# Context rows turned on VectorE in 32x32 squares, by way of DRAM, in place of transposes on TensorE

## The edit

From the thirteenth step on, the rows are no longer transposed by TensorE. VectorE transposes each 32x32 square in place of the whole (two instructions of 128x256 a step, into `squares`), nine and ten steps ahead. For each unit of three steps SyncE stores the squares to DRAM in four pieces, one for each 32 partitions, so that the squares of one column block land behind one another, and fetches the turned unit into `cT_in` once they have landed. ScalarE and the low part read `cT_in` in SBUF. The low part of the transposed rows is made by GpSimd in even steps and by VectorE in odd ones; GpSimd's low part of the rows is made two steps ahead. The context is loaded in four buffers of three steps, 128 partitions wide, of which the last 32 are zeroed at the start; the loads of three weights of the last block are issued after the first block's transfers.

```diff
+Q = 32
+NR = P // Q
+UJ = 3
+UC = 2 * UJ
+NU = B * SC // UC
...
+        squares = [sb(f"squares{i}", [P, DC * NR, UC, Q]) for i in range(2)]
+        cT_in = [sb(f"cT_in{i}", [P, DC * NR, UC, Q]) for i in range(2)]
...
+        def by_hand(p, j):
+            return isinstance(p, int) and p == 0 and j < 4 * UJ
+        def turned_rows(j):
+            c = 2 * (j % UJ)
+            return cT_in[j // UJ % 2][:, :, c:c + 2, :].rearrange("p n c s -> p c n s")
+        def squared(t, j):
+            return t[:, j % 2].rearrange("p c k (m s) -> p c (k m) s", m=NR)
...
+            def load_next(p, u):
+                sp.wait_ge(clo_done, p * JP + u * UJ - JP + 2 * UJ)
+                load_rows(p * 2 + (u + 1) // 2, (u + 1) % 4, slice(0, UC), ctx_loaded[(u + 1) % 4])
...
+            def store_turned(p, u):
+                sp.wait_ge(turned, p * JP + u * UJ - 3 * UJ)
+                to = dram["ctxT"][p * 4 + u].rearrange("(n c) m s -> c n m s", c=Q)
+                for m in range(NR):
+                    if m >= 2:
+                        sp.wait_ge(lo_done[m % 2], p * (JP // 2) + (u * UJ - UJ + 1 - m % 2) // 2)
+                    sp.dma_start(to[:, :, m], squares[u % 2][m * Q:(m + 1) * Q].rearrange("p n c s -> p n (c s)")).then_inc(stored, 16)
+            def fetch_turned(p, u):
+                sp.wait_ge(stored, p * 256 + u * 64 - 192)
+                sp.dma_start(cT_in[u % 2][:, :, :, :].rearrange("p (k m) c s -> p k (m c s)", k=DC),
+                             dram["ctxT"][p * 4 + u].rearrange("(k p) m s -> p k (m s)", p=P)).then_inc(fetched[u % 2], 16)
+            with sp.Fori(1, NP - 1) as p:
+                for u in range(4):
+                    load_next(p, u)
+                    store_turned(p, u)
+                    fetch_turned(p, u)
...
-            with sp.Fori(1, NP) as p:
-                for h in range(2):
-                    done = p * JP + (h + 1) * NJ - JP
-                    sp.wait_ge(clo_done, done)
-                    sp.wait_ge(t_done, done)
-                    load_batch(sp, ctx_in[h], dram["ctx_2048"][p * 2 + h], ctx_loaded[h])
...
         def _(pool):
+            def context_low(p, j):
+                p, j = p + j // JP, j % JP
+                pool.wait_ge(hi_done, p * JP + j + 1)
+                if isinstance(p, int) and p == 1 and j == 0:
+                    pool.wait_ge(lo_done[0], JP // 2)
+                nc.gpsimd.tensor_tensor(squared(cT_lo, j), turned_rows(j), squared(cT_hi, j), ALU.subtract).then_inc(lo_done[0], 1)
             def body(p, first, last):
                 for j in range(JP):
-                    row_low(p, j)
+                    if (j + AHEAD_T) % 2 == 0 and not (last and j + AHEAD_T >= JP) and not (first and j + AHEAD_T < JP):
+                        context_low(p, j + AHEAD_T)
+                    if not (last and j + AHEAD_K >= JP):
+                        row_low(p, j + AHEAD_K)
...
-                    if not (last and j + AHEAD_T >= JP):
+                    if by_hand(p, j + AHEAD_T):
                         transpose_context(p, j + AHEAD_T)
...
+                if by_hand(p, j):
+                    nc.scalar.activation(cT_hi[:, j % 2], t_view(j), ACT.Copy).then_inc(hi_done, 1)
+                else:
+                    nc.scalar.activation(squared(cT_hi, j), turned_rows(j), ACT.Copy).then_inc(hi_done, 1)
...
+            def turn_squares(p, j):
+                p, j = p + j // JP, j % JP
+                u, c = j // UJ, 2 * (j % UJ)
+                wait_context(dve, p, j)
+                if j % UJ == 0 and not (isinstance(p, int) and p * 4 + u < 6):
+                    dve.wait_ge(stored, p * 256 + u * 64 - 320)
+                for i in range(2):
+                    last = nc.vector.transpose(squares[u % 2][:, :, c + i, :],
+                                               ctx_in[u][:, c + i, :].rearrange("p (n s) -> p n s", s=Q))
+                last.then_inc(turned, 1)
...
-                    if not (last and j + AHEAD_T >= JP):
+                    if by_hand(p, j + AHEAD_T) or (j + AHEAD_T) % 2 and not (last and j + AHEAD_T >= JP):
                         context_low(p, j + AHEAD_T)
...
+                    for n in {0: (9,), 1: (9, 10)}.get(j % UJ, ()):
+                        if not (last and j + n >= JP) and not by_hand(p, j + n):
+                            turn_squares(p, j + n)
+            for u in range(4):
+                nc.vector.memset(ctx_in[u][P - Q:P, :, :], 0.0).then_inc(row_pad, 1)
...
+        dram["ctxT"] = nc.dram_tensor("ctxT", (NU, D, NR, UC * Q), F32, kind="Internal").ap()
...
-            mem["ctx_first"] = [first.enter_context(nc.sbuf_tensor(f"ctx_first{h}", [SP_, SC, D], F32)) for h in range(2)]
+            mem["ctx_first"] = [first.enter_context(nc.sbuf_tensor(f"ctx_first{u}", [P, UC, D], F32)) for u in range(4)]
```

More of the change, by code:

```diff
@@ L81, in linear_attention @@
         w_loaded = [sem(f"w_loaded{i}") for i in range(5)]
-        first_part = [sem(f"first_part{m}") for m in range(2)]
+        first_part, row_pad = sem("first_part"), sem("row_pad_zeroed")
+        turned, stored = sem("squares_turned"), sem("ctxT_stored")
+        fetched = [sem(f"ctxT_fetched{i}") for i in range(2)]
         bg_loaded = sem("bg_loaded")
@@ L90, in linear_attention @@
         ctx_in = mem["ctx_first"]
-        cT_hi, cT_lo = sb("cT_hi", [P, 2, 2, DC, SP_], F32R), sb("cT_lo", [P, 2, 2, DC, SP_], F32R)
+        cT_hi, cT_lo = sb("cT_hi", [P, 2, 2, DC, P], F32R), sb("cT_lo", [P, 2, 2, DC, P], F32R)
+        squares = [sb(f"squares{i}", [P, DC * NR, UC, Q]) for i in range(2)]
+        cT_in = [sb(f"cT_in{i}", [P, DC * NR, UC, Q]) for i in range(2)]
         ek = sb("ek", [SP_, 2, 2, D])
@@ L113, in t_view, with k_view @@
         def t_view(J):
-            return ps_t[J % 2][:, 0:4 * SP_].rearrange("p (c k s) -> p c k s", c=2, k=DC)
-        def k_view(J):
-            return ps_k[J % 2][0:SP_, :].rearrange("p (c d) -> p c d", c=2)
+            return ps_t[J % 2][:, :].rearrange("p (c k s) -> p c k s", c=2, k=DC)
+        def k_view(J, rows=SP_):
+            return ps_k[J % 2][0:rows, :].rearrange("p (c d) -> p c d", c=2)
         x_view = ps_x[:, :].rearrange("p (k d) -> p k d", k=DC)
@@ L128, in linear_attention @@
         ctx_loaded = mem["first_loaded"]
-        t_done, hi_done, lo_done = sem("ctxT_done"), sem("ctxT_hi_done"), sem("ctxT_lo_done")
+        t_done, hi_done = sem("ctxT_done"), sem("ctxT_hi_done")
+        lo_done = [sem(f"ctxT_lo_done{i}") for i in range(2)]
         k_done, e_done, m_done, f_done = sem("key_done"), sem("key_exp_done"), sem("key_relu_done"), sem("key_feature_done")
@@ L143, in rows, with wait_turned @@
         def rows(j):
-            c = 2 * (j % NJ)
-            return ctx_in[j // NJ][:, c:c + 2, :]
+            c = 2 * (j % UJ)
+            return ctx_in[j // UJ][0:SP_, c:c + 2, :]
+        def by_hand(p, j):
+            return isinstance(p, int) and p == 0 and j < 4 * UJ
+        def turned_rows(j):
+            c = 2 * (j % UJ)
+            return cT_in[j // UJ % 2][:, :, c:c + 2, :].rearrange("p n c s -> p c n s")
+        def squared(t, j):
+            return t[:, j % 2].rearrange("p c k (m s) -> p c (k m) s", m=NR)
+        def wait_turned(eng, p, j):
+            if j % UJ == 0:
+                u = j // UJ
+                eng.wait_ge(fetched[u % 2], p * 32 + u // 2 * 16 - 16)
         def over_pairs(eng, body):
@@ L155, in wait_context @@
         def wait_context(eng, p, j):
[L157 to L164, removed]
+            if isinstance(p, int) and p == 0 and j == 0:
+                eng.wait_ge(first_part, 32)
+            elif isinstance(p, int) and p == 0 and j == 1:
+                eng.wait_ge(ctx_loaded[0], 32)
+            elif j % UJ == 0:
+                eng.wait_ge(ctx_loaded[j // UJ], p * 32 + 32)
         @block.sync
@@ L169, in load_weight, with load_rows @@
                 sp.dma_start(w_nat[:, i], W_SRC[i].rearrange("(k p) d -> p k d", p=P)).then_inc(w_loaded[i], 16)
[L171 to L176, removed]
+            def load_rows(b, u, c, done):
+                rows_ = dram["ctx_2048"][b].rearrange("(p c) d -> p c d", c=SC)
+                dst, h = ctx_in[u], u % 2
+                sp.dma_start(dst[0:DMA_ROWS, c, :], rows_[0:DMA_ROWS, h * UC + c.start:h * UC + c.stop, :]).then_inc(done, 16)
+                sp.dma_start(dst[DMA_ROWS:SP_, c, :], rows_[DMA_ROWS:SP_, h * UC + c.start:h * UC + c.stop, :]).then_inc(done, 16)
+            for n, (u, c, done) in enumerate(((0, slice(0, 2), first_part), (0, slice(2, UC), ctx_loaded[0]),
+                                              (1, slice(0, UC), ctx_loaded[1]))):
+                sp.wait_ge(row_pad, u + 1)
+                load_rows(0, u, c, done)
+                if n == 0:
                     load_weight(0)
@@ L179, in _ @@
             load_weight(2)
-            load_batch(sp, ctx_in[1], dram["ctx_2048"][1], ctx_loaded[1])
+            for u in (2, 3):
+                sp.wait_ge(row_pad, u + 1)
```

(50 more changed lines are left out.)

## What the kernel has to compute

```python
def _L0_xattn_ref(query, kv, Wq, Wg, bg, Wkv, Wo):
    def _feature_map(x):
        return jnp.where(x > 0, x + 1.0, jnp.exp(x))
    ...
    kvp = kv @ Wkv.T
    k, v = jnp.split(kvp, 2, axis=-1)
    ...
    k = _feature_map(k.reshape(B, S, H, hd).transpose(0, 2, 1, 3))
    kv_summary = jnp.einsum('bhsd,bhse->bhde', k, v)
    k_sum = k.sum(axis=-2)
    z = 1.0 / (jnp.einsum('bhld,bhd->bhl', q, k_sum)[..., None] + EPS)
    attn = jnp.einsum('bhld,bhde->bhle', q, kv_summary) * z
    ...
x = x + _L0_xattn_ref(_layernorm(x, axis=-1), ctx_2048, ...)
x = x + _L0_ffn_ref(...)      # 8 experts, the best two of each token
x = x + _L1_xattn_ref(...)    # softmax attention over the same context
x = x + _L1_ffn_ref(...)      # a network with rounded weights
```

## Where the time went without the edit

| | |
|---|---|
| median time of 3 | 1583.58 us |
| the profiled execution: its time, its span | 1584.99 us, 1583.2 us |
| TensorE matmuls busy (share of the span) | 1481.2 us (94%) |
| VectorE, ScalarE, GpSimd busy | 1139.5 us (72%), 1045.6 us (66%), 556.7 us (35%) |
| first block, 200 to 400 us: TensorE, VectorE, ScalarE, GpSimd busy | 200.00, 128.48, 158.46, 61.88 us |
| the same stretch: granted clock of TensorE, DMA share, rate | 1.00, 0.25, 64 GB/s |
| DMA read and written in the whole kernel | 180.18 MB, 9.44 MB |

### Its profile

The page is one execution under the profiler, slowest core; times in us unless marked ns, Lnnn a source line. Parts: engine busy times, 40 slices in busy tenths (PEclk is TensorE's granted clock), DMA queues, the critical chain, the costliest instruction groups (busy, mean ns, idle before and its releaser), DMA issues. The chain is left out here.

```text
span 1583.2 us, 35836 instructions
## 1 busy us (share of the span) xinstructions
PE 1481.2 (94%) x11911; PEld 1323.7 (84%) x11911; DVE 1139.5 (72%) x2718; ACT 1045.6 (66%) x2154; POOL 556.7 (35%) x862
## 2 busy tenths in 40 slices
PE   8999999999999999999537999999988899999994
PEld 7999999999999999999527999999985556555562
DVE  5666666656666666666598999999955677777774
ACT  7878778778777877877417777777744434444341
POOL 3333333333333333333344444444423333333321
PEclk9999999999999999999658999999998999999997
DMA  9232223222212213310045666667646576667730
GB/s 237 55 78 78 53 63 78 57 60 78 77 39 78 78 39 78 78 53 26 13 167 169 223 226 214 233 211 236 196 138 165 125 181 157 155 155 180 181 88 9
DMA packets 80143, 190.18 MB, mean 120 GB/s; under 512 B 7377, under 2 KB 55849, under 8 KB 76224
## 3 DMA queue, kind: packets, MB, share of 16 engines
q1 hardware_dynamic: 70835, 174.43, 39.7%
q0 software_dynamic: 3552, 9.70, 3.1%
q10 hardware_dynamic: 5712, 5.51, 1.0%
HBM read 180.18 MB, written 9.44 MB: 120 GB/s over the span
## 5 line engine op out<-in xcount | busy, mean ns | idle before, releaser
L207 POOL TENSOR_TENSOR ctx_lo<-ctx_first,ctx_hi 125x512 fp32r<-125x512 f32 x192 | 233.3, 1215 | 514.5 <-ACT ctx_hi L419 514.5
L50 PE MATMUL ps_k<-wk_hi,cT_hi 128*125 128x256 f32 x768 | 231.7, 302 | 0.9 <-DVE cT_lo L506 0.8
L506 DVE TENSOR_TENSOR cT_lo<-ps_t,cT_hi 128x500 fp32r<-128x500 f32 x192 | 129.5, 675 | 141.2 <-ACT cT_hi L404 141.1
L50 PE MATMUL ps_g<-ctx_hi,fk_hi 125*128 125x258 f32 x768 | 218.6, 285 | 1.2 <-DVE fk_lo L519 1.1
L52 PE MATMUL ps_g<-ctx_hi,fk_lo 125*128 125x258 f32 x768 | 217.9, 284 | 0.0
L51 PE MATMUL ps_g<-ctx_lo,fk_hi 125*128 125x258 f32 x768 | 217.0, 283 | 0.0
L52 PE MATMUL ps_k<-wk_hi,cT_lo 128*125 128x256 f32 x768 | 216.1, 281 | 0.0
L51 PE MATMUL ps_k<-wk_lo,cT_hi 128*125 128x256 f32 x768 | 215.4, 281 | 0.0
L513 DVE SCALAR_TENSOR_TENSOR fk<-ps_k,ek 125x512 f32<-125x512 f32 x192 | 131.8, 686 | 59.0 <-ACT ek L412 59.0
L1055 POOL CAST wo_hi<-wo 128x256 fp32r<-128x256 f32 x231 | 109.9, 480 | 175.4 <-PE ps_h L52 175.4
L1171 ACT ACTIVATE ex_h<-ps_h,bias 128x256 f32<-128x256 f32 x231 | 109.9, 476 | 74.7 <-PE ps_h L52 69.0
(11 more groups left out here) (310 smaller groups left out, 4193.1 us busy)
## 6 DMA issues: line engine op xcount, KB each, us to landing
ctx_first<-in_ctx SPq DMA_DIRECT2D x31, 1344.0 KB
wi<-in_L_ffn_Wi SPq DMA_DIRECT2D x21, 1408.0 KB, 7.4
wo<-in_L_ffn_Wo SPq DMA_DIRECT2D x21, 1408.0 KB, 8.9
ctx_second<-in_ctx SPq DMA_DIRECT2D x24, 896.0 KB
c_ctx<-in_ctx SPq DMA_DIRECT2D x24, 896.0 KB
rows_out<-ex_y ACTq DMA_DIRECT2D x21, 256.0 KB, 7.3
ctx_first<-in_ctx SPq DMA_DIRECT2D x31, 156.0 KB
c_mask<-in_mask_BxS_bk SPq DMA_DIRECT2D x32, 93.8 KB, 6.9
```

What stands on the lines that cost most here:

```text
L50: nc.tensor.matmul(out, lhs[0], rhs[0], start=start, stop=False)
L207: nc.gpsimd.tensor_tensor(mem["ctx_lo"][:, j % 3, :, 0:D], rows(j), mem["ctx_hi"][:, j % 3, :, 0:D], ALU.subtract).then_inc(clo_done, 1)
L506: nc.vector.tensor_tensor(cT_lo[:, j % 2], t_view(j), cT_hi[:, j % 2], ALU.subtract).then_inc(lo_done, 1)
```

## Forecast, written ahead of the run

The prediction took TensorE to set the pace, with ScalarE close behind and DMA in doubt. From 1583.6 us it took a saving of about 45 and added 3 for memsets: 1542 us, range 1508 to 1605.

## Timing with the edit

Change in run time: -0.36%.

| | before | after |
|---|---|---|
| median, 6 runs each | 1584.37 us | 1579.28 us (1577.99 to 1580.66) |
| ratio of after to before | | 0.9964, 95% interval 0.9954 to 0.9974 |
| span of the profiled execution | 1583.2 us | 1577.0 us |
| TensorE matmuls busy | 1481.2 us (94%) | 1423.7 us (90%) |
| VectorE busy | 1139.5 us (72%) | 1257.0 us (80%) |

A forecast was written before the change was run, and what follows sets the result against it.

The forecast's parts named there:

- TensorE was the limit: Steps at 200 to 600 us: TensorE sets the pace; removing four transposes saves 0.44 us in 180 steps, at most 79 us.
- in order and with buffers two deep: ScalarE's step: at 3.14 us, close behind TensorE's 3.44, it would give back 10 to 15 us of the saving.
- VectorE's price: VectorE's step: two added transposes cost 0.7 us, half its low parts go away, giving 2.9 us a step.
- DMA is the doubt: Store and fetch round trip: 10.6 to 11 us for three steps at times, 3.55 to 3.65 a step, saving about 45 us.
- 3 us for the memsets at the start: Kernel start: four memsets ahead of the first loads cost some 3 us.
- The strongest way to the other side: Stores of 768-byte pieces run well below 260 GB/s; three steps take 12.1 us, kernel about 1614 us; chance of slower 0.27.

## Review

### Why the prediction was right in its direction and wrong in its size

The change took the context transposes off TensorE in 180 of 192 steps, put 32x32 transposes on VectorE with a round trip through DRAM, and gave GpSimd half of a low part. The forecast was 1542 us, 42 us faster; measured were 1579.28 against 1584.37 us, 5 us faster, a ratio of 0.9964.

The main cause of the small gain: VectorE's transposes were put into its order as one pair, two pairs and none in three steps (a step is 250 context rows). ScalarE gets no further in its order until VectorE has made the features, and VectorE's features stand behind those transposes, 1.42 us of them in the full step. ScalarE then came so late to the copy of a batch's sums that TensorE, never idle in 400 us of the kernel before, stood 9.9 us of 400 for it. With the same work spread evenly, one pair in each step, that wait was gone and a step took 3.677 us in place of 3.801 (before: 3.894); the kernel took 1555.45 us, a ratio of 0.9805. So 0.12 of the 0.35 us that a step had lost were the bursts; what the rest was is shown only in part, as said below.

Point by point:

- That TensorE was the limit and that its transposes held it for 0.44 us a step, up to 79 us: the runs agree. With the transposes on VectorE and GpSimd's share both left out, a step took 3.586 us, within 0.13 of the 3.45 that this price gives, and one break of TensorE a pair of batches (12 steps), about 1.4 us long, accounts for most of that.
- That ScalarE, "in order and with buffers two deep", would give back 10 to 15 us: this is the step that failed. The loads were set against TensorE's 3.44 us one engine at a time, as averages: 3.14 for ScalarE, 2.9 for VectorE, 1.8 for GpSimd. The averages were nearly right (3.00, 3.13 and 1.87 us measured, from 157.7, 164.6 and 98.2 us of 200 at 3.80 us a step). But an average says nothing of where in its order an engine does the work, and here the fullest step of VectorE held up the others. A step lost 0.35 us, 65 us in all, where the forecast took back 34 of its 79 us, 10 to 15 of them here. Spreading the transposes brought 0.12 of it back and leaving nearly all of them out 0.18. With GpSimd's share nearly left out too it was 0.215, and that run had a break of its own: the product with the gate met GpSimd and grew from 425 to 1140 ns. What GpSimd's share costs by itself stays open: TensorE waited 8.9 us of 400 for it, still 7.0 with the transposes spread, and no run took this away without a new break elsewhere. ScalarE's own wait for the features rose from 18.0 to 78.4 us of 400, but its size is no measure of the loss: 61.5 us of it were left with the transposes nearly left out.
- VectorE's price: the transposes take 411 ns each, 0.82 us a step against 0.7 assumed. That VectorE's instructions with two SBUF inputs sit out GpSimd's was not in the sum at all: the features' low part grew from 686 to 920 ns. Yet with GpSimd's new instruction nearly left out the kernel took 1584.6 us, 5 us more than with it. The features' low part was back at 686 ns, but the product with the gate grew from 425 to 1320 ns, and TensorE's wait for the features' low part behind it from 1.8 to 12.8 us of 400.
- "DMA is the doubt", 3.55 to 3.65 us a step because of it: wrong. The rate was as expected, 206 GB/s at a share of 0.77, but ScalarE never waited for a fetch. With nearly all bytes of the round trip left out (80 GB/s) a step stayed at 3.801 us. The saving did shrink, but for another reason than the one given.
- 3 us for the memsets at the start: about right for its term. The first load was issued 1.75 us later (2.54 against 0.79), and ScalarE's first instruction on the keys starts at 15.80 us against 12.81. But the copy of the first batch's sums came 10.9 us late. The other 8 us lie, as the waits read and no run proved, where rows for a fifth unit, needed nine steps ahead, x and weights are all wanted in the first 30 us: the load of x was issued at 24.77 us in place of 5.97, behind a wait for a buffer, and VectorE stood 6.6 us for it. Issuing x first moved the wait to the context rows (8.1 us) and gained nothing. What would cure the start wasn't tried.
- The strongest way to the other side was slow stores. That did not happen: each store of 192 KB landed in a median of 3.1 us. A kernel slower than the one before, 1597.77 us, did come out, but by giving the whole low part back to VectorE.

### What to carry to other kernels

When work moves from the engine that sets the pace to one with slack on average, write out the receiving engine's order for each step, with all that falls into it, and find the step in which another engine's next instruction stands behind the new work. Here, with buffers mostly two deep, that step cost TensorE time that no average showed. Spread such work over the steps first: here it was worth 0.124 us a step, more than the 0.093 that the change itself brought, with not one instruction less. Don't read an engine's total wait as the price: follow it to what the limiting engine stands for. Looking ahead also has a price at the start, since what is used nine steps ahead must be loaded nine steps sooner; in the first 60 us VectorE waited 8.1 us for such rows once the load of x no longer stood in front of them.

### What the runs showed of the hardware

- Three times the DMA traffic (206 against 69 GB/s) left the engines alone: with the traffic cut to 80 GB/s the busy time of TensorE's matmuls, VectorE, ScalarE and GpSimd in 400 to 600 us stayed within 0.4 us of the changed kernel's.
- A VectorE instruction with two SBUF inputs that starts during a GpSimd instruction more than doubled here: the features' low part from 0.69 to 1.61 us, and the product with the gate from 425 to 1320 ns in the run in which another instruction of GpSimd was cut from 128x512 to 128x32 elements. Shortening one GpSimd instruction moved the collisions to other VectorE instructions.
- VectorE transposed 128x256 fp32 values in 32x32 squares in 411 ns, and 128x32 in 188. The stores of 192 KB in pieces of 768 bytes landed in a median of 3.1 us, the 768 KB fetches in 4.4 us.
